# No drains at the ends of the stages' programs; SyncE clears a stage's semaphores after the stage's last written row of x

## The edit

The drain at the end of each program, the `done` semaphores and the counts kept for them are gone. The empty step that held the drain is still in the order. SyncE waits for the stage's own last row on `x_written` before it clears the stage's semaphores.

```diff
@@ class Core
-        self.done = {e: nc.alloc_semaphore(f"done_{e}") for e in COMPUTE}
@@ class Stage
-        self.sems, self.loads, self.transfers, self.bytes, self.ends = [], [], [], 0, {}
+        self.sems, self.loads, self.transfers, self.bytes = [], [], [], 0
@@ Stage.on
                 self.core.programs[engine].append((f"{self.name}{p}", self.gated(engine, program, p)))
-            self.ends[engine] = parts + max([s.ends.get(engine, 0) for s in self.core.stages[:-1]], default=0)
         return add
@@ Stage.gated
             yield from steps
             yield
-            eng.drain().then_inc(self.core.done[engine], 1)
         return whole
@@ sync_program
     for stage in core.stages[:-2]:
-        for engine, value in stage.ends.items():
-            sp.wait_ge(core.done[engine], value)
+        stage.x_is_written(sp, B - 1)
         numbers = [s.num for s in stage.sems]
         sp.sem_clear(range(min(numbers), max(numbers) + 1)).then_inc(core.cleared, 1)
```

## The computation

```python
x = _layernorm(x + _L0_attn_ref(x, ...), axis=-1)                  # l0a
x = _layernorm(x + _L0_xattn_ref(x, ctx_1024, mask, ...), axis=-1) # l0x
x = _layernorm(x + _L0_ffn_ref(x, ...), axis=-1)                   # l0f
...                                                                # l1a l1x l1f, l2a l2x l2f
x = _layernorm(x + _L3_attn_ref(x, ...), axis=-1)                  # l3a
x = _layernorm(x + _L3_xattn_ref(ctx_1024, x, ...), axis=-1)       # l3x
x = _layernorm(x + _L3_ffn_ref(x, ...), axis=-1)                   # l3f
return x
```

## The kernel as it stood

| what | value |
|---|---|
| time, median of 3 runs | 467.22 us (467.1 to 467.45) |
| profiled execution, slowest core | 467.5 us span |
| all cores | 460.0 to 467.5 us |
| TensorE matmul busy | 389.0 us (83%) |
| VectorE busy | 334.1 us (71%) |
| ScalarE busy | 233.1 us (50%) |
| GpSimd busy | 127.2 us (27%) |
| granted TensorE clock, slowest core | 0.912 |

### Profiler output for the unedited kernel

One profiled execution on the slowest core, in us unless ns is written; L12 is line 12 of the kernel. 1 busy time (PEld: TensorE's weight loads), 2 busy tenths in 40 slices (PEclk: granted clock), 3 DMA queues, 4 the chain that ended last, 5 costly groups with the idle time before them and its releaser, 6 DMA issues.

```text
span 467.5 us, 8369 instructions; the slowest of 8 cores (460.0 to 467.5 us)
## 1 busy us (share of the span) xinstructions
PE 389.0 (83%) x2884; PEld 310.0 (66%) x2884; DVE 334.1 (71%) x955; ACT 233.1 (50%) x660; POOL 127.2 (27%) x223
## 2 busy tenths in 40 slices
PE   2388977989999899987468797899999999878845
PEld 2246556766878778866256554588988898866613
DVE  3987878767968666599885568455476465689787
ACT  1346666368766667697232469572321212432432
POOL 4234120149003350123545334100010003122443
PEclk9877978999999999999765889889999999999956
DMA  7700310005000000200170004400500004000000
GB/s 197 247 1 1 66 37 2 0 2 181 3 0 1 2 1 0 86 1 2 38 223 1 1 1 126 146 1 0 181 1 1 1 1 106 0 3 0 1 1 22
DMA packets 10239, 19.75 MB, mean 42 GB/s; under 512 B 2518, under 2 KB 6646, under 8 KB 9686
## 3 DMA queue, kind: packets, MB, share of 16 engines
q1 hardware_dynamic: 9008, 18.23, 12.6%
q10 hardware_dynamic: 1190, 0.99, 0.9%
HBM read 18.95 MB, written 0.26 MB: 41 GB/s over the span
## 4 chain that ended last, share of the span: by engine, by line
PE 58%; DVE 20%; ACT 11%; issue 5%; DMA 2%; POOL 1%; POOLq 1%; ACTq 1%; DVEq 1%; SPq 0%
PE bank L866 5%; PE bank L854 4%; PE bank L855 4%; PE bank L1129 4%; PE bank L1119 4%; PE bank L1216 4%; PE bank L1139 4%; PE bank L615 3%; PE bank L1160 3%; PE bank L1199 3%; PE bank L602 3%; ACT l1a_e L1295 2%; PE bank L632 2%; DMA w_rows<-in_rows 2%; PE bank L1177 2%
## 5 line engine op out<-in xcount | busy, mean ns | idle before, releaser
L899 ACT ACTIVATE l2f_sg<-bank 128x256 f32<-128x256 f32 x32 | 11.6, 382 | 25.7 <-PE bank L855 25.7
L948 DVE TENSOR_TENSOR l2f_h<-l2f_sg,bank 128x256 f32<-128x256 f32 x32 | 12.8, 418 | 15.0 <-ACT l2f_sg L899 14.8
L1295 ACT ACTIVATE l1a_e<-bank,l1a_top 128x128 f32<-128x128 f32 x64 | 18.1, 423 | 4.7 <-DVE l1a_top L1390 4.7
L855 PE MATMUL bank<-l2f_xT,l2f_w_l2f_w 128*128 128x256 f32 x64 | 19.9, 395 | 0.0
L854 PE MATMUL bank<-l2f_xT,l2f_w_l2f_w 128*128 128x256 f32 x64 | 19.7, 391 | 0.0
L866 PEld LDWEIGHTS bank<-l2f_w_l2f_w,l2f_h 128*128 128x128 f32 x128 | 18.3, 195 | 1.9 <-DVE l2f_h L948 0.5
L866 PE MATMUL bank<-l2f_w_l2f_w,l2f_h 128*128 128x128 f32 x128 | 18.8, 279 | 0.4 <-DVE l2f_h L948 0.3
L705 ACT ACTIVATE l2x_e<-l2x_e,l2x_top 128x77 f32<-128x77 f32 x64 | 16.7, 349 | 1.8 <-DVE l2x_top L742 1.7
L1392 DVE TENSOR_TENSOR l3a_w<-bank,w_const 128x512 f32<-128x512 f32 x16 | 10.2, 684 | 9.3 <-PE bank L1160 9.1
L1295 ACT ACTIVATE l1x_e<-bank,l1x_top 128x77 f32<-128x77 f32 x64 | 15.1, 365 | 3.0 <-DVE l1x_top L1390 3.0
L705 ACT ACTIVATE l0x_e<-bank,l0x_top 128x77 f32<-128x77 f32 x64 | 14.6, 357 | 2.9 <-DVE l0x_top L742 2.8
(11 more groups left out here) (520 smaller groups left out, 1242.6 us busy)
## 6 DMA issues: line engine op xcount, KB each, us to landing
l2x_fb<-in_fside SPq DMA_DIRECT2D x4, 616.0 KB, 9.4
l2f_w_l2f_w<-in_l2f_w SPq DMA_DIRECT2D x1, 2048.0 KB, 10.9
w_l1a_qkv<-in_l1a_qkv SPq DMA_DIRECT2D x1, 1536.0 KB, 10.7
l1x_w_l1x_wkv<-in_l1x_wkv SPq DMA_DIRECT2D x1, 1024.0 KB, 8.7
l2f_w_l2f_w<-in_l2f_w SPq DMA_DIRECT2D x1, 1024.0 KB, 13.0
l1f_w_l1f_wide<-in_l1f_wide SPq DMA_DIRECT2D x1, 960.0 KB, 6.8
w_l1a_out<-in_l1a_out SPq DMA_DIRECT2D x1, 512.0 KB, 12.2
w_l1f_w<-in_l1f_w SPq DMA_DIRECT2D x2, 256.0 KB, 11.5
```

The costliest lines, as they stand in the source:

```text
L855: pe.matmul(pu(c, p)[0:m, :], wu, res.xT[:, p, :], start=True, stop=True).then_inc(hidden_done[p], 1)
L1295: last = act.activation(e[:, p, h, :], scores_in(p, c)[:, h - h0, :], ACT.Exp, bias=top[:, p, h:h + 1])
```

## A guess before measuring

The last-ending chain was taken as mostly TensorE (58%), then VectorE (20%) and ScalarE (11%). Gains of 0.7, 1.4 and 0.8 us sum to 2.9, of which 2.3 reach the end: 464.9 us, range 462.6 to 467.2.

## Timing with the edit

Change in run time: -1.5%.

The changed kernel took 460.14 us (median of 4 runs, 458.19 to 461.88) against 467.20 us before (467.10 to 467.45): a ratio of 0.9845, 95% interval 0.9817 to 0.9873, so 7.2 us less (0.0155 x 467.2).

A forecast was written before the change was run, and what follows sets the result against it.

The forecast's parts named there:

- Which part of the change acts: The drains' gaps carry the gain; SyncE's earlier clearing buys little, at most 0.1 us sooner for l2a's weights.
- The records are not the cost: Drain records, medians 0.45 us on ScalarE and VectorE, 0.98 on TensorE, are mostly waiting; the gap left behind costs.
- TensorE's term: Gaps behind TensorE's 30 drains, hidden more often: a tenth of 6.9 us, 0.7 us, on its 58% of the chain.
- VectorE's term: 30 gaps of 0.23 us behind VectorE's drains, 6.9 us; by its 20% of the chain about 1.4 us.
- ScalarE's term: 30 gaps behind ScalarE's drains, estimated at 0.23 us each, times its 11% of the chain: 0.8 us.
- The discount: Whole kernel: of the summed 2.9 us some 2.3 reach the end, as eight cores and interleaved lanes give part back.
- The way to a loss: Earlier weight loads and GpSimd fills meet VectorE's and TensorE's work, interleaving falls out of step: 468.5 us; chance slower 0.08.

## Afterwards

### Why the prediction named the right cause and a third of its size

**The main cause.** The kernel became 7.2 us faster, 0.9845 of the time, because 30 drains are gone from each engine's instruction stream. With the drains replaced by instructions that only count, and the clearing of semaphores as late as that allows, the kernel took 0.9833 of the time before; with all drains kept and only the earlier clearing, 0.9998.

**Which part of the change acts: right.** The prediction put the gain on the drains' gaps and none on the earlier clearing. It read that the load of l2a's weights, for which TensorE waited, was issued 0.27 us behind the write of the row that the new wait asks for, and that the stall would stay. (It is the only such wait behind a clearing; at the start TensorE also waits for x and for the first stage's weights, which the change doesn't touch.) The stall stayed, 3.47 us after against 4.16 before (the load came 0.12 us sooner behind that row, for the 0.1 forecast at most), and weights that arrive up to 42 us earlier elsewhere bought nothing: with the earlier clearing alone the kernel took 0.9998 of the time before.

**The records are not the cost: right.** The drains' records have medians of 0.45 us on VectorE and 0.98 us on TensorE, 30 on each. Had TensorE's been the cost, its drains alone would have been worth 29 us; they were worth 3.5. The record covers the time in which work already under way ends: at the change from l3x to l3f VectorE's last operation ended at 448.49 us and the drain's record at 448.54. The Trainium skill (Perfetto Trace Analysis, section "Sequencer-only Instruction (DRAIN, etc)") says that such a record begins when the instruction's semaphore waits are satisfied and ends with its execution; the trace agrees, as no drain of this kernel waits on a semaphore and the records still span 8 ns to 3.7 us, from a drain right behind another to one with a line of matmuls and weight loads ahead of it.

**TensorE's term: the step that failed.** The prediction gave TensorE a tenth of 30 gaps of 0.23 us, 0.7 us, as its stream is refilled behind its weight loads. With the drains put back on TensorE alone the kernel took 0.9920 of the time, 3.5 us more than without (uncertain by 2.4; 3.8 us by the mean span of the eight cores, with a standard error of 0.4). This term alone is 2.8 of the 4.9 us of gain that the forecast was short of. Two things were wrong in it. A drain holds the weight loads back as well as the matmuls, so a TensorE gap is longer than VectorE's: in l1x twelve matmuls took 1.77 us from the first to what follows them with the drain, and 1.31 without, 0.46 us for one drain, with a hole of 0.46 us in the weight loads. And the hiding was guessed and not counted: ten of the 30 drains cost TensorE 3.8 us between them, where three were assumed. The row that tells it was in the profile before, a piece of 0.26 us called "issue" between two groups of matmuls of one line, with no releaser; the weight loads' row had 0.46 us for the same spot, and the larger is the true one.

**VectorE's term: larger than forecast in the median, but not refuted.** The prediction weighted 6.9 us of gaps by VectorE's 20% of the chain and had 1.4 us. With the drains put back on VectorE alone the kernel took 0.9899, 2.5 us over the changed kernel, uncertain by 2.3; by the mean span of the eight cores it is about 1.8. In the traces the delays at VectorE's drains sum to 5.0 us for the 6.9, so by these medians a third to a half of them reached the end, and not 20%. A reason can be given that wasn't tested: the share of the chain is an average over the span, and the drains stand at the ends of stages, where VectorE writes the row of x for which the next stage waits. Nor did one gap stand for all. At the change from l3x to l3f the gap was 0.65 us and on the chain; but with a counting instruction in the drain's place 0.45 us of it remained, so that only 0.20 are the drain's.

**ScalarE's term: not refuted.** 0.8 us were forecast and 1.2 measured, with an uncertainty that is larger than either.

**The discount: not borne out.** The prediction cut its sum of 2.9 us to 2.3, as eight cores and interleaved lanes give part back. The runs show no such return: in the mean span of the eight cores, the drains put back on TensorE cost 3.8 us and those put back on the other three engines 2.8, together 6.6 of the 6.8 that all of them cost. A return of 0.6 us would be too small to be excluded.

**The way to a loss: did not come.** Earlier loads and GpSimd's earlier fills were to meet VectorE's and TensorE's work, at 468.5 us. With the loads early and all drains kept, the kernel took 0.9998 of the time before.

### What to carry to other kernels

A drain's price is the gap behind it, read from the first row behind it that has its operands and is idle by "issue", and on TensorE from the weight loads' row rather than the matmuls'; count the drains for which that row exists and don't weight them by an engine's share of the whole chain. Idle time by "issue" beside a drain needn't all be the drain's, though: a run with an instruction in its place that only counts shows how much of it goes. Where the last result that a stage writes already implies that all its work is done, let that count free what the stage used. If the count has to come from the engine itself and needn't stand for finished work, an instruction that only increments cost nothing here, while the drain cost 7 us over 120 of them.

### What the hardware did that was not expected

- A drain on TensorE stops the weight loads behind it: 0.46 us of hole in them, 0.26 us in the matmuls, and 0.46 us of time lost.
- VectorE stood idle for 0.23 us behind one drain and for 0.65 us behind another. Of the 0.65, 0.45 us were there on all eight cores with an instruction of 21 ns in the drain's place, and in the changed kernel, where neither stood, there was no idle time; what this piece is stays open.
- 120 instructions that increment a semaphore and wait for nothing, of 17 to 51 ns each, left the time at 0.9833 of the kernel before, no worse than without them (0.9845).
- 3 MB of l2f's weights loaded from 259 us on instead of 285 us, in the midst of l2x, slowed nothing that could be measured.
